# An LSTM decoder's hidden state split into two 16-bit halves: low half by a scan, o gate into PSUM, feed-forward pieces set out anew

**Profiler page.** How to read it: one execution, slowest core, us unless ns; L and a number is a source line. 1 busy time by engine, 2 the same in 40 slices (tenths; PEclk the granted TensorE clock), 3 DMA queues, 4 the chain that set the end, 5 groups by cost and what they waited for, 6 DMA issues and landing times.

```text
span 725.9 us, 29086 instructions
## 1 busy us (share of the span) xinstructions
PE 552.2 (76%) x10352; PEld 456.8 (63%) x10352; DVE 509.2 (70%) x3804; ACT 316.7 (44%) x2000; POOL 83.0 (11%) x288
## 2 busy tenths in 40 slices
PE   6998999888888888888875576776777667677753
PEld 5766878667777777777764455565555555556542
DVE  5787888898777777777776565665666666566565
ACT  2676555555555555555553233333333333333320
POOL 7673011000000000000000011011011001101101
PEclk9997555555555555555555555555555555555555
DMA  8990000000000000000000000000000000000001
GB/s 326 385 389 11 3 4 2 4 3 3 4 1 0 0 0 0 0 0 0 0 3 2 1 3 0 0 0 0 0 0 0 0 0 0 0 0 0 1 1 23
DMA packets 5764, 21.19 MB, mean 29 GB/s; under 512 B 2625, under 2 KB 2755, under 8 KB 3654
## 3 DMA queue, kind: packets, MB, share of 16 engines
q1 hardware_dynamic: 4134, 19.64, 7.2%
q0 software_dynamic: 768, 0.53, 0.3%
q10 hardware_dynamic: 800, 0.20, 0.1%
HBM read 19.98 MB, written 0.39 MB: 28 GB/s over the span
## 4 chain that ended last, share of the span: by engine, by line
issue 78%; PE 7%; DVE 6%; POOL 4%; DMA 3%; ACT 2%; POOLq 1%; SPq 0%; DVEq 0%
DMA X<-xg 3%; POOL rt L495 2%; PE p_a L507 1%; PE p_x L507 1%; PE p_b L507 1%; PE zA L507 1%; POOL ru L495 1%; DVE prod L1487 1%; ACT p_x L1159 1%; POOL rstd L495 1%; DVE qsum L1212 1%; DVE G L1493 1%; POOLq L494 1%; DVE ha L1506 1%; PE p_t L507 0%
## 5 line engine op out<-in xcount | busy, mean ns | idle before, releaser
L1159 ACT ACTIVATE p_x<-G 128x8 f32<-128x8 f32 x576 | 103.8, 180 | 217.4 <-DVE G L1493 217.4
L507 PE MATMUL zA<-ha,Ua 128*128 128x8 f16 x1149 | 113.7, 175 | 70.8 <-DVE ha L1506 68.4
L1487 DVE SCALAR_TENSOR_TENSOR prod<-G 128x16 f32<-128x16 f32 x576 | 101.2, 176 | 80.8 <-ACT G L1153 77.1
L1506 DVE TENSOR_TENSOR ha<-osc,p_x 128x8 f16<-128x8 f32 x576 | 93.8, 163 | 85.2 <-ACT p_x L1159 81.7
L507 PEld LDWEIGHTS zA<-ha,Ua 128*128 128x128 f16 x1149 | 82.0, 105 | 113.4 <-DVE ha L1506 104.6
L1153 ACT ACTIVATE G<-zA 128x24 f32<-128x24 f32 x384 | 72.6, 189 | 127.4 <-PE zA L507 125.3
L507 PE MATMUL zA<-ha,Ul 128*128 128x8 f16 x1149 | 105.6, 168 | 0.0
L1493 DVE SCALAR_TENSOR_TENSOR G<-prod 128x8 f32<-128x8 f32 x576 | 96.1, 167 | 6.6
L1499 DVE TENSOR_SCALAR osc<-G 128x8 f32<-128x8 f32 x576 | 95.0, 165 | 0.0
L507 PE MATMUL zA<-hb,Ua 128*128 128x8 f16 x1149 | 92.4, 174 | 0.5 <-DVE hb L1512 0.2
L507 PEld LDWEIGHTS zA<-ha,Ul 128*128 128x128 f16 x1149 | 86.0, 109 | 0.1
(11 more groups left out here) (288 smaller groups left out, 1579.5 us busy)
## 6 DMA issues: line engine op xcount, KB each, us to landing
X<-xg SPq DMA_DIRECT2D x8, 1024.0 KB, 15.2
XT<-xt SPq DMA_DIRECT2D x8, 1024.0 KB, 17.0
ca<-packa SPq DMA_DIRECT2D x2, 512.0 KB, 16.6
ca<-packa SPq DMA_DIRECT2D x1, 768.0 KB
ca<-packa SPq DMA_DIRECT2D x1, 264.5 KB, 3.4
emb<-table,hidx POOLq DMA_INDIRECT x16
ca<-packa SPq DMA_DIRECT2D x1, 210.5 KB
out<-fin SPq DMA_DIRECT2D x2, 96.0 KB, 1.9
```

The costliest lines, as they stand in the source:

```text
L507: return pe.matmul(o, l, r, start=start, stop=stop, skip_group_check=True)
L1159: act.activation(tc[d], G[d][:, 1 - par, 0, :], ACT.Tanh, scale=0.5).then_inc(L["tanhc"][d], 1)
L1487: v.scalar_tensor_tensor(prod[d][:, :, :], G[d][:, par, 2:4, :], 1.0, G[d][:, par, 0:2, :], ALU.add, ALU.mult).then_inc(L["prod"][d], 1)
L1506: v.tensor_tensor(ha[d][:, :], osc[d][:, :], tc[d], ALU.mult).then_inc(L["ha"][d], 1)
```

**Starting point.**

- time, median of 3: 727.43 us
- the profiled execution: 727.68 us, span 725.9 us
- granted TensorE clock, mean of the span: 0.543 of full speed
- TensorE / VectorE / ScalarE / GpSimd busy: 76% / 70% / 44% / 11%
- chain that ended last: issue 78%, PE 7%, DVE 6%, POOL 4%, DMA 3%, ACT 2%

**Task.**

```python
def step(carry, xw):                      # 192 steps, batch 8, hidden 128
    h, c = carry
    z = xw + h @ U
    i, f, g, o = jnp.split(z, 4, axis=-1)
    i, f, g, o = sigmoid(i), sigmoid(f), tanh(g), sigmoid(o)
    c = f * c + i * g
    h = o * jnp.tanh(c)
    return ((h, c), h)
...
dec = _lstm(rep @ Wd + bd, Ud, return_sequences=True)
h = h + dec @ Wo + bo
...                                       # feed-forward on layernorm(h)
weights = x @ wr + br                     # the best 95 of 192 tokens are kept
y = gelu(x @ w1 + b1) @ w2 + b2
```

**Patch.** The decoder's `ha` becomes every third column of a 24-column tile `dec_sub`, whose other columns hold a constant; the o gate and tanh of the cell go to every third column of a 24-column piece of a PSUM bank, `dec_mul`, whose remaining columns hold 0. One scan over the 24 columns (state = state * dec_mul - dec_sub) gives, in every third column, (o + 1) * 0.5 * scale * tanh(c) - ha, the low half. The full h is made after the scan and ahead of VectorE's feed-forward piece. The scaling of o stands ahead of the cell. TensorE puts the o gate's two high products behind the other gates' low products. The feed-forward pieces stand at other steps, the last one behind the 16th step, and two of VectorE's operations of the GELU become one.

```diff
+        dec_sub = sb("dec_sub", [128, 3 * B], F16)
+        dec_out = sb("dec_out", [128, 3 * B], F16)
...
+        dec_mul = p_x[0][:, 2 * B:5 * B]
+        def third(ap, k):
+            return ap.rearrange("p (b k) -> p b k", k=3)[:, :, k]
+        dec_o, dec_tc = third(dec_mul, 1), third(dec_mul, 2)
+        dec_ha, dec_hb = third(dec_sub[:, :], 2), third(dec_out[:, :], 2)
...
 TensorE, recur
                 pe.wait_ge(L["ha"][d], t + 1)
-                for g in range(4):
+                for g in range(4 if h_high is None else 3):
                     high(g)
                 pe.wait_ge(L["hb"][d], t + 1)
                 for g in range(3):
                     last = low(g)
                 last.then_inc(L["zgfi"][d], 1)
+                if h_high is not None:
+                    high(3)
                 low(3).then_inc(L["zo"][d], 1)
 TensorE, mlp (step u of each piece)
-  u: 1 f_mm, 2 fcen, 3 fvar, 6 fbc, 7 and 8 u_mm, 9 r_mm, 11 and 12 y2_mm, 13 ab_mm
+  u: 1 f_mm, 2 fcen, 4 fvar, 7 fbc, 8 and 9 u_mm, 10 r_mm, 13 and 14 y2_mm, CH_T (behind step 15) ab_mm
 ScalarE, step
+                if out is not None:
+                    act.wait_ge(L["hfull"][d], t)
-                act.activation(G[d][:, par, 4, :], o_bank[d][:, zp * B:(zp + 1) * B], ACT.Tanh,
+                act.activation(G[d][:, par, 4, :] if out is None else dec_o, o_bank[d][:, zp * B:(zp + 1) * B], ACT.Tanh,
                                scale=Z_ACT).then_inc(L["ogate"][d], 1)
                 act.wait_ge(L["cell"][d], t + 1)
-                act.activation(tc[d], G[d][:, 1 - par, 0, :], ACT.Tanh, scale=0.5).then_inc(L["tanhc"][d], 1)
+                act.activation(tc[d] if out is None else out, G[d][:, 1 - par, 0, :], ACT.Tanh, scale=0.5).then_inc(L["tanhc"][d], 1)
 ScalarE, mlp
-  u: 1 sq and cen, 7 usq, 8 wrow, 9 uth, 12 ab
+  u: 2 sq and cen, 9 usq (now with the scale GELU_C ** 0.5), 11 uth, 12 wrow, 15 ab
 VectorE
+            def decoder_state(t):
+                v.wait_ge(L["tanhc"][0], t + 1)
+                v.wait_ge(L["osc"][0], t + 1)
+                v.tensor_tensor(dec_ha, osc[0][:, :], dec_tc, ALU.mult).then_inc(L["ha"][0], 1)
+                v.wait_ge(L["ha"][0], t + 2)
+                v.tensor_tensor_scan(dec_out[:, :], dec_mul, dec_sub[:, :], 0.0, ALU.mult, ALU.subtract).then_inc(L["hb"][0], 1)
+            def decoder_full(h_out):
+                v.tensor_tensor(h_out, osc[0][:, :], dec_tc, ALU.mult).then_inc(L["hfull"][0], 1)
...
-                    cell(0, t, u % 2)
-                    scaled_o(0, t, u % 2)
-                    state_high(0, t, h_out)
-                    state_low(0, t, h_out)
+                    scaled_o(0, t, u % 2, dec_o)
+                    cell(0, t, u % 2)
+                    decoder_state(t)
+                    decoder_full(h_out)
                     if behind:
                         mlp(u, k - 1)
 VectorE, mlp
-  u: 0 h2, 2 var to rstd, 5 xn, 6 parts, 7 uin, 8 uin2, 9 ug, 11 parts (lower half)
+  u: 0 h2, 3 var to rstd, 6 xn, 7 parts, 10 uin2, 11 ug, 14 parts (lower half)
-                    v.tensor_scalar(uin[:, :], usq[:, :], GELU_C, 1.0, ALU.mult, ALU.add).then_inc(S["uin"], 1)
-                    v.tensor_tensor(uin2[:, :], uin[:, :], p_b[:, 0:256], ALU.mult).then_inc(S["uin2"], 1)
+                    v.scalar_tensor_tensor(uin2[:, :], usq[:, :], 1.0, p_b[:, 0:256], ALU.add, ALU.mult).then_inc(S["uin2"], 1)
```

More of the change, by code:

```diff
@@ L191, in build @@
         usq = sb("usq", [128, 256])
-        uin = sb("uin", [128, 256])
         uin2 = sb("uin2", [128, 256])
@@ L223, in build @@
             "iseed inewton eseed enewton esq f_mm h2 fcen fsq cenc fvar varp vseed newton fbc xn "
-            "r_mm wrow u_mm usq uin uin2 uth ug y2_mm bt at ab_mm ab wc_mm wcol equal beats pool_beats rank keep fin out"
+            "r_mm wrow u_mm usq uin2 uth ug y2_mm bt at ab_mm ab wc_mm wcol equal beats pool_beats rank keep fin out"
         ).split()}
@@ L806, in inputs, with recur @@
                         last.then_inc(L["zo"][d], 1)
-            def recur(d, net, t, par):
+            def recur(d, net, t, par, h_high=None, h_low=None):
                 def high(g):
                     for part in (Ua, Ul):
-                        mm(z(g, d, par), U(part, net, g), ha[d][:, :], start=False)
+                        mm(z(g, d, par), U(part, net, g), ha[d][:, :] if h_high is None else h_high, start=False)
                 def low(g):
-                    return mm(z(g, d, par), U(Ua, net, g), hb[d][:, :], start=False)
+                    return mm(z(g, d, par), U(Ua, net, g), hb[d][:, :] if h_low is None else h_low, start=False)
                 pe.wait_ge(L["ha"][d], t + 1)
-                for g in range(4):
+                for g in range(4 if h_high is None else 3):
                     high(g)
@@ L883, in mlp @@
                 if u == 1:
+                    pe.wait_ge(L["hfull"][0], CH_T * k + (T + CH_T))
                     mm(p_t[0:D, 0:CC], A("Wo"), hist[:, :]).then_inc(S["f_mm"], 1)
@@ L887, in mlp @@
                     mm(p_small[:, 0:CC], Bc("center"), h2[:, :]).then_inc(S["fcen"], 1)
-                elif u == 3:
+                elif u == 4:
                     pe.wait_ge(S["fsq"], k + 1)
                     mm(p_a[:, 0:1], sq[:, :], Bc("mean")[:, 0:1]).then_inc(S["fvar"], 1)
-                elif u == 6:
+                elif u == 7:
                     pe.wait_ge(S["newton"], 12 * k + 12)
                     mm(p_a[:, CC:2 * CC], rstd[:, :].broadcast_to([128, 128]), A("ident")).then_inc(S["fbc"], 1)
-                elif u in (7, 8):
-                    h = u - 7
+                elif u in (8, 9):
+                    h = u - 8
                     pe.wait_ge(S["xn"], k + 1)
                     mm(p_b[:, h * 128:h * 128 + 128], Bc("w1", 65)[:, h * 128:h * 128 + 128], xn[:, :]).then_inc(S["u_mm"], 1)
-                elif u == 9:
+                elif u == 10:
                     mm(p_a[:, 256:256 + CC], Bc("wr", 65), xn[:, :]).then_inc(S["r_mm"], 1)
-                elif u == 11:
+                elif u == 13:
                     pe.wait_ge(S["ug"], k + 1)
                     mm(p_x1[:, 0:CC], A("w2a"), ug[:, 0:128], stop=False)
-                elif u == 12:
+                elif u == 14:
                     mm(p_x1[:, 0:CC], A("w2b"), ug[:, 128:256], start=False).then_inc(S["y2_mm"], 1)
-                elif u == 13:
+                elif u == CH_T:
                     pe.wait_ge(S["bt"], k + 1)
@@ L917, in dec_body @@
                         extra[u]()
-                    recur(0, 2, k * CH_T + (T + u), 0)
+                    recur(0, 2, k * CH_T + (T + u), 0, dec_ha, dec_hb)
+                if behind:
+                    mlp(CH_T, k - 1)
             rivals = wrow[0:1, :].rearrange("p (h t b) -> p h t b", h=2, b=B)
@@ L934, in _ @@
             pe.wait_ge(L["hb"][0], 2 * T + 1)
-            for u in range(CH_T):
+            for u in range(CH_T + 1):
                 mlp(u, CHUNKS - 1)
@@ L1149, in beside, with step @@
                             ins.then_inc(S["xk_img"], 1)
-            def step(d, t, par, zp):
+            def step(d, t, par, zp, out=None):
                 act.wait_ge(L["zgfi"][d], t + 1)
@@ L1173, in mlp @@
             def mlp(u, k):
-                if u == 1:
+                if u == 2:
                     act.wait_ge(S["fcen"], k + 1)
@@ L1178, in mlp @@
                     act.copy(cen[:, :], p_small[0:D, 0:CC]).then_inc(S["cenc"], 1)
-                elif u == 7:
+                elif u == 9:
                     act.wait_ge(S["u_mm"], 2 * k + 2)
[L1181 to L1185, removed]
+                    act.activation(usq[:, :], p_b[:, 0:256], ACT.Square, scale=GELU_C ** 0.5).then_inc(S["usq"], 1)
+                elif u == 11:
                     act.wait_ge(S["uin2"], k + 1)
@@ L1188, in mlp @@
                 elif u == 12:
+                    act.wait_ge(S["r_mm"], k + 1)
+                    act.copy(wrow[:, bass.ds(k * CC, CC)], p_a[:, 256:256 + CC]).then_inc(S["wrow"], 1)
+                elif u == 15:
                     act.wait_ge(S["ab_mm"], k + 1)
@@ L1193, in dec_body @@
                 for u in range(CH_T):
-                    step(0, k * CH_T + (T + u), u % 2, 0)
+                    step(0, k * CH_T + (T + u), u % 2, 0, dec_tc)
                     if behind:
@@ L1200, in _ @@
                 dec_body(k, True)
-            for u in range(CH_T):
+            for u in (2, 9, 12, 11, 15):
                 mlp(u, CHUNKS - 1)
@@ L1494, in cell, with scaled_o @@
                                        ALU.add).then_inc(L["cell"][d], 1)
-            def scaled_o(d, t, par):
+            def scaled_o(d, t, par, o=None):
                 v.wait_ge(L["ogate"][d], t + 2)
-                v.tensor_scalar(osc[d][:, :], G[d][:, par, 4, :], 1.0, 0.5 * H_SCALE, ALU.add,
+                v.tensor_scalar(osc[d][:, :], G[d][:, par, 4, :] if o is None else o, 1.0, 0.5 * H_SCALE, ALU.add,
```

(28 more changed lines are left out.)

**Outcome.** The edit hardly moved the run time (-0.42%).

The changed kernel took 724.73 us (median of six runs, 723.45 to 725.01) against 727.6 us before (six runs, 726.98 to 728.07): a ratio of 0.9958, 95% interval 0.9945 to 0.9971. It is faster by 2.9 us, 0.4%, where 7 us were forecast.

A forecast was written before the change was run, and what follows sets the result against it. The decoder's once-per-step chain of waits was taken to bound the kernel, with the low half ending last. 192 steps x 0.04 us = 7.7 us gained, less about 0.7 us in the last chunk, gave 720.4 us; range 714.5 to 727.5.

The forecast's parts named there:

- the gain per step: Decoder step without a feed-forward piece: low half ends near 414.03 instead of 414.07, about 0.04 us gained, 192 steps, 7.7 us.
- The low half of h ends last in a step without a piece: Decoder step on VectorE: low half ends at 414.07, after the eighth high product starts at 414.06; gates start 0.34 us behind.
- The scan takes 0.18 to 0.21 us: VectorE's scan over 24 elements: 0.18 us at full rate, 0.21 us if the feedback halves the rate.
- A scan of 0.30 us, the way to a slower kernel: Low half 0.05 us later in 96 to 192 free steps, about 735 us; chance of slower 0.12.
- Steps whose piece holds TensorE up gain 0.05 us: Decoder steps with no wait for the low half: two high products moved behind the low ones give 2 x 0.03, some 0.05 us.
- The scaling of o, moved ahead of the cell and reading PSUM, fits without a cost: VectorE in the decoder step: o gate comes 0.05 us later, its scaling still fits between products and cell, no cost.
- Pieces meet comparisons in the last chunk, 0.7 us: Decoder's last chunk: moved pieces now meet comparisons, costing about 0.7 us of the gain.

**Why the prediction was wrong.**

In what follows the high half of h is its 16-bit rounding, the low half what the rounding leaves, and the full h the unsplit value; the high and low products are TensorE's matmuls on them. A free step is one of the decoder's 192 steps that no feed-forward piece delays; a chunk is 16 steps.

The direction and the main cause were right; the gain was forecast at 7 us and measured at 2.9 us (0.9958, interval 0.9945 to 0.9971; a second measurement gave 3.8 us, 0.9941, 0.9922 to 0.9960). The step that failed is the gain per step, 0.04 us forecast and 0.027 measured; besides, a delay in every 16th step had been put at nothing. Main cause of the measured outcome: the scan ends 0.41 us behind the start of the high half of h, where full h and subtraction had ended at 0.44 us, so a free decoder step takes 1.592 us instead of 1.619. With the scan replaced by the two old operations and all else as changed, the kernel took 730.05 us against 724.31 on the same chip; the free step was back at 1.62 us.

- *The low half of h ends last in a step without a piece.* Right. Before the change TensorE's low products started 0.06 us behind the subtraction's end, after it 0.06 us behind the scan's end, and both times the high products had been issued already.
- *The scan takes 0.18 to 0.21 us.* Right: 207 ns for 24 elements. At the 1 ns per element that a plain operation needs (414 ns for 256 elements), 24 would take an estimated 183 ns, from the 166 ns of one on 8. The Trainium skill, "DVE: opcode table, instruction layouts, handler registers and perf-mode slots", section "Datapath and trigger behaviour", says that the built-in scan runs at half throughput; by that the 24 elements cost an estimated 25 ns more. The trace agrees, with 24 ns, though a single length cannot tell half the rate from a fixed cost. A scan of 0.30 us, the way to a slower kernel, did not come.
- *0.04 us are gained per step, 192 times, 7.7 us.* This is the term that was mis-sized. I had the scan start 0.19 us behind the high half's start and end at 0.40, against 0.44 for the subtraction. Over many free steps the scan starts at 0.203 and ends at 0.410, and the subtraction had ended at 0.438, so the step gains 0.027 us. Over the decoder's 191 distances from gates to gates that is 5.2 us, 2.5 less than forecast. A hundredth of a microsecond taken from one neighbouring row, 192 times, is 2 us.
- *Steps whose piece holds TensorE up gain 0.05 us from moving the o gate's two high products behind the other gates' low ones.* The size was right, the count was not: outside the first and the last chunk there is one such step per chunk (1.68 us before, 1.63 after); the others with pieces took 1.62 or 1.63 us before, about as free ones. With the old order of products put back the kernel took 724.91 us against 724.31: that one step went back to 1.68 us, and the first step of each chunk (the first and the last chunk aside) fell from 1.61 to 1.59 us. I had judged all piece steps from the one row I looked at.
- *The scaling of o, moved ahead of the cell and reading PSUM, fits without a cost.* Right in free steps, wrong in the 16th of each chunk but the first, which takes 1.66 us: the scaling starts 0.20 us behind VectorE's two products for the cell instead of 0.09, and the cell waits behind it in VectorE's order. The operation that read PSUM last before it is the feed-forward piece of the 15th step, on partitions 64 to 127, while the scaling reads from partition 0. With the piece reading partitions 0 to 63 and nothing else changed, the step fell to 1.59 us; with TensorE's transpose of that step moved away it stayed at 1.66 us. In the last chunk, with the full h, which reads PSUM from partition 0, put between the piece and the scaling, the scaling started 0.08 us behind the products instead of 0.20. This matches the Trainium skill, "VectorE: DVE Perf Modes", section "Two Vector instructions with no wait between them": an instruction whose input from PSUM starts in another group of 32 partitions than the last one read there is held until all earlier ones have finished. The trace agrees: the scaling starts 0.03 us behind the end of the products. Before the change the scaling read SBUF and stood behind the cell. Ten such steps inside the measured distances cost 10 x 0.07 = 0.7 us.
- *Pieces meet comparisons in the last chunk, 0.7 us.* The size was right, 0.68 us, but by luck, as the place was not. VectorE's part (a GELU operation beside an equality comparison) was 0.19 us; the greater part was TensorE, where the variance product was moved onto the step that already held the ranking's eight transposes: that step grew from 1.71 to 2.17 us. With these pieces set apart both steps fell to 1.60 us and the last chunk from 24.80 to 24.03 us.

The sum from the traces: 191 x 0.027 = 5.2 us from free steps; 0.7 lost in the 16th steps, 0.7 in the last chunk and 0.2 in the first steps of the chunks, which stayed at 1.61 us; 0.5 to 0.6 back from the step with the long piece and from two long steps of the first two chunks that did not recur; together about 4.1 us, which is what the decoder gave (310.32 to 306.19 us). The tail, from the last gates to the end, is about 0.2 us longer: in the last chunk's 16th step an operation of the ranking now runs behind the moved piece, and the cell starts 0.89 us behind the gates instead of 0.43, while the two GELU operations made one give some 0.3 us back. The 4.2 us between the two profiled executions lie just outside the first measurement's interval (2.1 to 4.0 us) and inside the second's (2.9 to 5.7 us). In the profiles the stretches whose code is the same repeat within 0.5 us, and the start of the decoder moves by 0.9 us, so I put the difference between these 4.2 us and the 2.9 us of the medians to the time ahead of the encoder; that is not shown, as the other executions have no profile.

Left open: in the first step of each chunk inside ScalarE's loop the o gate starts 0.16 us behind the gates instead of 0.09, which delays the cell by 0.02 us. With the old order of products on TensorE it starts 0.11 us behind and the cell is not delayed, so the new order is part of it; why the first step alone shows it, no run tells.

**What to carry to other kernels.**

In a chain that repeats 192 times, measure the step in the trace at 0.01 us, over many steps, before multiplying: count which steps are held by which wait instead of taking one step for all. When an operation is moved onto other data or another place, ask what the instructions ahead of it on its engine last touched, since here a PSUM operand at another partition cost it its overlap with its neighbour, 0.07 us a step. Moving pieces of work to new steps needs a look at every step of the special last round, on every engine.

**What the runs showed of the hardware that was not expected.**

In these runs VectorE starts an independent small operation 0.09 us behind one that takes 0.17 us; where the last PSUM read ahead of it began at partition 64 and its own begins at 0, it starts 0.20 us behind, even with operations on SBUF alone in between. A scan over 24 columns, from PSUM and a 16-bit tile, takes 207 ns, and starts 0.03 us behind the end of the operation whose result it waits for.
